# A fourth place for probabilities, and rows of maxima and contexts read by ScalarE and GpSimd instead of VectorE

## The chip, the cores and the metric

The kernel runs on one core of a Trainium2 chip. The metric is the device time of one execution in microseconds (us), as the median of several runs. The engines are TensorE (PE, with its weight loads as PEld), VectorE (DVE), ScalarE (ACT), GpSimd (POOL) and the queue of SyncE (SP), which issues transfers. They run side by side and wait for each other through semaphores; each takes its own instructions in order.

## The reference

A sequence of 2048 tokens with 256 features goes through four residual steps: attention a, an expert layer, attention b, and the same expert layer again.

```
x = x + attn_a(layernorm(x))      # 16 heads of 16 features, causal, linear position bias
x = x + ffn(layernorm(x))         # 64 experts, the best 8 a token, and a shared expert with a gate
x = x + attn_b(layernorm(x))      # keys and values through a latent of 64 features, causal
x = x + ffn(layernorm(x))
# in both attentions:
scores = q k^T (+ bias), / sqrt(16), causal;  w = softmax(scores);  ctx = w v;  out = ctx Wo + bo
```

Everything is computed in 32-bit floats. The change concerns the softmax and the contexts of both attentions, and the place of two weights of the expert layer.

## The kernel before

**The core of an attention.** After the projections, each attention layer runs its core (`attention` in each engine's program, after the projections). The 16 heads go in four groups of four (G = 4, GH = 4), the queries in four blocks of 512 (NB = 4). BLOCKS (L44) is the order of the 16 blocks: group after group, blocks upwards in the first three groups and downwards in the last. The core does for every block:

- *Maxima* ("max" items). TensorE multiplies queries by keys into one of three PSUM banks (`max_banks`, NMAX = 3, used in turn), 512 columns at a time (L1617, with the causal cut added at L1623), and VectorE reduces each bank to a maximum per row (L2076, L2082). A block with number b takes 8 + 16b to 10 + 16b such items, 136 in a group. At the end VectorE takes the maximum over the chunks, negated (`neg_max`, L2092).
- *Turn.* TensorE transposes the 128 x 16 negated maxima into a bank of maxima (L1631). VectorE casts them to their high part (L2102) and subtracts that for the low part (L2104). SP then writes both as extra rows into the queries' operand (L952, four transfers), so that the scores' matmul subtracts the maximum by itself. The scores of the block wait for these transfers (L1639).
- *Scores* ("qk"). The unit is 128 keys by up to 512 queries for four heads. TensorE makes the scores in two pairs (L1645) into two double banks (`exp_banks`), and ScalarE takes the exponential of each pair (L1287) into `probs`, which has NP = 3 places, one for a unit. On the diagonal GpSimd cuts the triangle (L1125). A block b has 4(b + 1) units.
- *Sums* ("pv"). TensorE multiplies the probabilities by the values (L1659), accumulating over the block's units in one further bank. The values carry a column of ones, so the denominators come along. ScalarE copies the result out (`sums`, L1296).
- *Context* ("ctx"). TensorE transposes the sums into a bank of maxima (L1671), and VectorE takes the reciprocals of the denominators (L2114) and multiplies (L2118) into `context`. In the last group the contexts are then transposed again (L1680), split into two parts (L1303, L2129) and projected (L1482).

**What sets the order.** A planner in Python, `core_plan` (L128), writes down one list of items before the kernel is built, and every engine walks that list, picking its own part. It keeps a clock for TensorE, VectorE, ScalarE and GpSimd with a fixed cost for each item (a reduction 152 + 512/0.96 ns, a turn 600 and a context 720 ns of VectorE, an exponential 170 + 0.832 ns an element of ScalarE), and always takes the item that could start first. A score may be planned only when the product of the unit NP before it has been. A turn is placed behind the first two maxima of the next block (L138). The next group's operands are loaded once the scores of the group before the last have been made (L960).

**Semaphores.** `max_free` counts every bank of maxima that VectorE has read; TensorE waits for the count before it writes a bank again (`max_bank`, L1575), and so do SP in front of the row transfers (L949) and in front of the experts' weights (L837).

**Memory.** The core's tiles and those of the expert layer lie over each other. The router's weights `g_raw` and the shared expert's `sh_weights` are loaded at the end of the core (L835, L836) into places 1 and 0 of `fetched` (L575, L576), which the experts use only later.

## Time and profile before

| | us |
|---|---|
| median of three runs | 1960.78 |
| lowest and highest of them | 1959.51, 1972.94 |
| the profiled execution: its own time | 1972.84 |
| its span, first to last instruction | 1970.3 |
| TensorE, VectorE, ScalarE, GpSimd busy in the span | 1697.0, 1437.4, 1117.9, 683.5 |
| granted clock of TensorE, mean | 0.880 |

The median is what counts; the rows below come from the one profiled execution, whose time stands near the highest of the three runs. In the profile a group of instructions is a line of the program with an engine and an operation. "Busy" is its time in work, "mean" the duration of one, and "idle before" the time that the engine stood still just ahead of it, with what ended that. An idle engine is not a loss in itself: it matters where another one waits for what it does next.

### The profile page before, as it was taken

To read this page: it belongs to the slowest core of one execution; us is meant where nothing else is said; L and a number is where in the kernel's file an instruction comes from. 1 tells how busy PE (TensorE), PEld (TensorE's weight loads), DVE (VectorE), ACT (ScalarE), POOL (GpSimd) and SP (SyncE) were. 2 spreads that over 40 slices of the span, in tenths; PEclk is the share of its full clock that TensorE was granted. 3 is DMA by queue.
4 is the path that set the end of the run, shared out by engine and by line. 5 is a ranking of instruction groups with operands and counts; after the bars stand their busy time and mean duration, and the time that the engine had idled before them with its cause. 6 is when DMAs were issued, how large, how long until landed. Compare 5 with 4: busy or idle time off the path is not lost.

```text
span 1970.3 us, 36352 instructions
## 1 busy us (share of the span) xinstructions
PE 1697.0 (86%) x12410; PEld 1048.7 (53%) x12410; DVE 1437.4 (73%) x3081; ACT 1117.9 (57%) x1975; POOL 683.5 (35%) x764
## 2 busy tenths in 40 slices
PE   6899999999978798987788999999998777989810
PEld 5545444445556677775334454544455566777710
DVE  5678889887477764886547789898774778558843
ACT  2145757567556667764232557575675567777610
POOL 6000101001247546545660001010012575664466
PEclk9678989889979989998985779897899899999965
DMA  6540120300075656665853203021001655666643
GB/s 235 170 70 2 28 41 18 50 1 2 26 269 159 182 166 195 207 197 184 247 172 62 41 1 55 13 43 24 1 2 36 261 171 185 195 199 207 199 151 117
DMA packets 127905, 225.94 MB, mean 115 GB/s; under 512 B 15364, under 2 KB 91028, under 8 KB 123444
## 3 DMA queue, kind: packets, MB, share of 16 engines
q1 hardware_dynamic: 103152, 156.49, 26.3%
q0 software_dynamic: 24576, 67.14, 12.6%
q8 instruction: 105, 1.72, 0.4%
q14 instruction: 72, 0.59, 0.1%
HBM read 124.20 MB, written 98.84 MB: 113 GB/s over the span
## 4 chain that ended last, share of the span: by engine, by line
PE 56%; DVE 13%; DMA 10%; issue 7%; POOL 6%; ACT 4%; SPq 1%; DVEq 0%; ACTq 0%; POOLq 0%
PE late_banks L1659 14%; PE late_banks L1617 11%; PE exp_banks L1645 8%; PE late_banks L1449 6%; PE exp_banks L1466 6%; POOL ring_t L1043 4%; DMA ring_t<-token_rows,index_t 3%; DVE chunk_max_t L2076 3%; DVE inter_t L1957 3%; DMA ring_t<-expert_rows,rows_of_t 2%; DMA expert_rows<-outs_t 2%; PE late_banks L1424 2%; POOL ring_t L1038 2%; PE late_banks L1482 2%; PE late_banks L1623 2%
## 5 line engine op out<-in xcount | busy, mean ns | idle before, releaser
L1287 ACT ACTIVATE probs_t<-exp_banks 128x1024 f32<-128x1024 f32 (+3 forms) x640 | 539.0, 896 | 326.4 <-PE exp_banks L1645 323.6
L2076 DVE TENSOR_REDUCE chunk_max_t<-late_banks 128x1 f32<-128x512 f32 (+1 forms) x960 | 602.0, 682 | 105.9 <-PE late_banks L1617 87.2
L1125 POOL TENSOR_SCALAR_AFFINE_SELECT probs_t<-probs_t 128x512 f32<-128x512 f32 x128 | 81.5, 637 | 814.2 <-ACT probs_t L1287 814.2
L1659 PE MATMUL late_banks<-probs_t,values_t 128*32 128x512 f32 (+3 forms) x2560 | 325.0, 583 | 1.9 <-POOL probs_t L1125 1.1
L1449 PE MATMUL late_banks<-tokensT_t,fetched_t 128*128 x2048 | 300.9, 292 | 10.1 <-ACT fetched_t L1191 5.0
L1043 POOL DMA_INDIRECT ring_t<-expert_rows,rows_of_t x256 | 244.4, 955 | 186.3 <-DVE x_sb_t L1975 126.3
L1038 POOL DMA_INDIRECT ring_t<-token_rows,index_t x256 | 251.8, 984 | 132.0 <-PE late_banks L1424 77.9
L1957 DVE TENSOR_TENSOR inter_t<-late_banks,silu_t 64x256 f32<-64x256 f32 x512 | 217.4, 425 | 86.5 <-ACT silu_t L1208 74.5
L1449 PEld LDWEIGHTS late_banks<-tokensT_t,fetched_t 128*128 128x128 f32 x2048 | 256.8, 197 | 40.8 <-issue 21.3
L1617 PE MATMUL late_banks<-contextT_t,Qp_t 50*128 50x512 f32 (+7 forms) x640 | 236.5, 516 | 8.2 <-DVE chunk_max_t L2076 2.1
L1466 PE MATMUL exp_banks<-fetched_t,inter_t 64*128 64x128 f32 x2048 | 186.9, 302 | 40.9 <-DVE inter_t L1957 39.7
L1617 PE MATMUL late_banks<-Kp_t,Qp_t 50*128 50x512 f32 (+7 forms) x640 | 215.8, 471 | 2.1 <-DVE chunk_max_t L2076 1.5
L1191 ACT ACTIVATE fetched_t<-weights_t 128x384 f32 x320 | 158.9, 519 | 66.9 <-PE exp_banks L1466 57.5
L1975 DVE SCALAR_TENSOR_TENSOR x_sb_t<-ring_t,row_top_t,x_sb_t 128x256 f32<-128x256 f32 x256 | 122.8, 480 | 96.2 <-DMA ring_t<-expert_rows,rows_of_t 91.9
L1617 PEld LDWEIGHTS late_banks<-contextT_t,Qp_t 50*128 50x128 f32 (+1 forms) x640 | 116.3, 221 | 130.9 <-DVE chunk_max_t L2076 102.6
L1466 PEld LDWEIGHTS exp_banks<-fetched_t,inter_t 64*128 64x128 f32 x2048 | 137.3, 190 | 84.2 <-DVE inter_t L1957 62.9
L1617 PEld LDWEIGHTS late_banks<-Kp_t,Qp_t 50*128 50x128 f32 (+1 forms) x640 | 103.9, 203 | 133.9 <-DVE chunk_max_t L2076 100.0
L1214 ACT ACTIVATE outs_t<-exp_banks 128x512 f32<-128x512 f32 x256 | 150.6, 588 | 40.4 <-PE exp_banks L1466 21.1
L1645 PE MATMUL exp_banks<-Qp_t,contextT_t 52*128 52x512 f32 (+7 forms) x640 | 149.5, 442 | 13.9 <-DMA Qp_t<-neg_lo_t 9.9
L1645 PE MATMUL exp_banks<-Qp_t,Kp_t 52*128 52x512 f32 (+7 forms) x640 | 142.2, 422 | 7.5 <-ACT probs_t L1287 5.3
L1623 PE MATMUL late_banks<-cut_t,ident_t 64*128 64x128 bf16 (+1 forms) x1024 | 128.8, 230 | 0.0
L1424 PE MATMUL late_banks<-ident_t,ring_t 128*128 128x128 f32 x512 | 99.6, 292 | 31.3 <-DMA ring_t<-token_rows,index_t 25.9
(225 smaller groups left out, 1839.7 us busy)
## 6 DMA issues: line engine op xcount, KB each, us to landing
expert_rows<-outs_t SPq DMA_DIRECT2D x256, 256.0 KB
weights_t<-in_experts SPq DMA_DIRECT2D x8, 1728.0 KB, 13.7
Qp_t<-q_rows SPq DMA_DIRECT2D x12, 768.0 KB
weights_t<-in_experts SPq DMA_DIRECT2D x4, 2112.0 KB, 9.6
q_rows<-part_hi_t SPq DMA_DIRECT2D x16, 512.0 KB, 3.5
k_rows<-part_hi_t SPq DMA_DIRECT2D x16, 512.0 KB, 4.4
Kp_t<-k_rows SPq DMA_DIRECT2D x8, 768.0 KB
q_rows<-part_lo_t SPq DMA_DIRECT2D x16, 256.0 KB, 4.6
```

What stands on the lines that cost most here:

```text
L1038: pool.indirect_dma_start(ring[:, slot, :], None, token_rows[f][:, :], bass.IndirectOffsetOnAxis(ap=index[h][:, n:n + 1], axis=0))\
L1043: pool.indirect_dma_start(ring[:, slot, :], None, expert_rows[f][h][:, :], bass.IndirectOffsetOnAxis(ap=rows_of[:, t, k:k + 1], axis=0))\
L1191: act.activation(fetched[:, n % NFETCH, blk, :], weights[:, bass.ds(fetches[n][blk], EW)], ACT.Copy)\
L1287: act.activation(probs[:, e % NP, 2 * p:2 * p + 2, off:QB], exp_banks[sq % 2][:, :, off:QB], ACT.Exp, scale=D ** -0.5).then_inc(exp_done, 1)
L1449: last = pe.matmul(bank[:, blk * P:(blk + 1) * P], fetched[:, n % NFETCH, blk, k * P:(k + 1) * P], tokensT[:, bass.ds(starts_of[n][blk] + ...
L1466: last = pe.matmul(down_bank(n, side)[:, blk * P:(blk + 1) * P], inter[rows, n % 2, blk * P:(blk + 1) * P], fetched[rows, n % NFETCH, blk, ...
L1617: last = pe.matmul(bank[:, begin:end], Qp[s][rows, p, t * P:(t + 1) * P], Kp[s][rows, p, c * QB:c * QB + end - begin], start=True, stop=c < b)
L1623: last = pe.matmul(bank[:, end - P + a * HALF:end], ident16[rows, a, :], cut16[rows, a, a * HALF:P], start=False, stop=a == 1)
L1645: last = pe.matmul(exp_banks[sq % 2][:, hh, off:QB], Kp[s][rows, p, j * P:(j + 1) * P], Qp[s][rows, p, b * QB + off:(b + 1) * QB], start=T ...
L1659: last = pe.matmul(pv_banks[n % NPV][32 * h:32 * h + 32, off:QB], values[:, j, GH * g + h, :], probs[:, e % NP, h, off:QB], start=(j == 0) ...
L1957: dve.tensor_tensor(inter[side * EI:(side + 1) * EI, n % 2, :], up, silu[0:EI, n % 2, :], ALU.mult)\
L2076: op = dve.tensor_reduce(chunk_max[:, b, p, chunk_row(r), chunk_col(b, r, c)], bank[:, 0:n].rearrange("q (p k) -> q p k", p=len(parts)), A ...
```

## The change

1. `probs` gets four places (NP = 4). The planner and all waits that depend on NP follow.
2. Turns: ScalarE copies the transposed maxima twice, into `neg_hi` (rounded to the high part) and into the new tile `neg_all`. GpSimd subtracts the one from the other into `neg_lo`. VectorE has no part in a turn any more, and SP waits for GpSimd's `neg_low` instead of `max_free`.
3. Contexts of the first three groups: ScalarE copies the transposed sums with their denominators from the bank into the new `ctx_turned`. Three banks of maxima later (SCALE_BEHIND = 3) an item "scale" follows in the plan: VectorE takes the reciprocals from SBUF, and GpSimd multiplies into `context`. The contexts of the last group stay as they were.
4. Banks of maxima read by ScalarE are counted by a new semaphore `max_eased`; `slot_freed` tells which semaphore and count belong to an item.
5. The planner charges turns to ScalarE (480 ns) and GpSimd (550), contexts of three groups to ScalarE (420), and scales to VectorE (180) and GpSimd (1000).
6. The router's and the shared expert's weights go to place 2 of `fetched`, and SP waits for all scaled contexts before it loads them.

```diff
-NP = 3
+NP = 4
+SCALE_BEHIND = 3
+def by_scalar(item):
+    return item[0] == "turn" or item[0] == "ctx" and item[1] < G - 1
 # core_plan
         elif kind == "turn":
             issue = pe = whole(start + TURN)
-            dve = max(dve, pe + SIGNAL) + 600
-            max_bank_free[uses % NMAX] = dve + 50
+            act = max(act, pe + SIGNAL) + 480
+            max_bank_free[uses % NMAX] = act + 50
             uses += 1
-            turned[item[1:]] = dve + ROWS_BACK
+            pool = max(pool, act + 50) + 550
+            turned[item[1:]] = pool + ROWS_BACK
...
         elif kind == "ctx":
             issue = pe = whole(start + CTX)
-            dve = max(dve, pe + SIGNAL) + 720
-            max_bank_free[uses % NMAX] = dve + 50
+            if by_scalar(item):
+                act = max(act, pe + SIGNAL) + 420
+                max_bank_free[uses % NMAX] = act + 50
+                to_scale.append((uses + SCALE_BEHIND, ("scale", *item[1:]), act + 50))
+            else:
+                dve = max(dve, pe + SIGNAL) + 720
+                max_bank_free[uses % NMAX] = dve + 50
+                contexts_at["ctx", item[2]] = dve + 50
             uses += 1
...
+        if to_scale and uses > to_scale[0][0]:
+            _, scale, there = to_scale.pop(0)
+            plan.append(scale)
+            dve = max(dve, there) + 180
+            pool = max(pool, dve + 50) + 1000
 # tiles
+        neg_all = tile("neg_all", [GH * TPB, 2, P], F32, core)
+        ctx_turned = tile("ctx_turned", [P, 2, TPB * GH, D + 1], F32, core)
+        inv_turned = tile("inv_turned", [P, 2, TPB * GH], F32, core)
-        sh_weights = fetched[:, 0, 0, :]
-        g_raw = fetched[:, 1, 0, 0:KC * GC]
+        sh_weights = fetched[:, 2, 0, :]
+        g_raw = fetched[:, 2, 1, 0:KC * GC]
 # SP
+            sp.wait_ge(ctx_scaled, (f + 1) * SCALES)
             sp.dma_start(g_raw, A["router"]).then_inc(g_in, 16)
...
-                    sp.wait_ge(max_free, layer * MU + mu_of["turn", g, b] + 1)
+                    sp.wait_ge(neg_low, n + 1)
 # GpSimd
+                    if item[0] == "turn":
+                        n = block_no(layer, item[1], item[2])
+                        pool.wait_ge(neg_high, n + 1)
+                        pool.wait_ge(*slot_freed(layer, item))
+                        pool.tensor_tensor(neg_lo[:, n % 2, :], neg_all[:, n % 2, :], neg_hi[:, n % 2, :].bitcast(F32),
+                                           ALU.subtract).then_inc(neg_low, 1)
+                    elif item[0] == "scale":
+                        _, g, b = item
+                        n = scale_no(layer, g, b)
+                        pool.wait_ge(inv_ready, n + 1)
...
+                        pool.tensor_tensor(out.rearrange("p t (h d) -> p t h d", h=GH),
+                                           ctx_turned[:, n % 2, :, 0:D].rearrange("p (t h) d -> p t h d", h=GH),
+                                           inv.broadcast_to([P, TPB, GH, D]), ALU.mult).then_inc(ctx_scaled, 1)
 # ScalarE
+                    elif item[0] == "turn":
...
+                        act.wait_ge(max_product, mu + 1)
+                        if n >= 2:
+                            act.wait_ge(neg_in, 64 * (n - 1))
+                        act.activation(neg_hi[:, n % 2, :], bank, ACT.Copy).then_inc(neg_high, 1)
+                        act.activation(neg_all[:, n % 2, :], bank, ACT.Copy).then_inc(max_eased, 1)
+                    elif item[0] == "ctx" and by_scalar(item):
...
+                        act.wait_ge(max_product, mu + 1)
+                        if n >= 2:
+                            act.wait_ge(ctx_scaled, n - 1)
+                        act.activation(ctx_turned[:, n % 2, :, :],
+                                       max_banks[mu % NMAX].rearrange("p (t r) -> p t r", r=2 * D)[:, :, 0:D + 1], ACT.Copy)\
+                            .then_inc(max_eased, 1)
 # TensorE
             def max_bank(n):
                 if n >= NMAX:
-                    pe.wait_ge(max_free, n - NMAX + 1)
+                    layer, at = (n - NMAX) // MU, (n - NMAX) % MU
+                    pe.wait_ge(*slot_freed(layer, slot_items[at]))
 # VectorE
-                    elif item[0] == "turn":
...
-                        dve.tensor_copy(neg_hi[:, n % 2, :], bank).then_inc(neg_high, 1)
-                        dve.wait_ge(neg_high, n + 1)
-                        dve.tensor_tensor(neg_lo[:, n % 2, :], bank, neg_hi[:, n % 2, :].bitcast(F32), ALU.subtract)\
-                            .then_inc(max_free, 1)
+                    elif item[0] == "scale":
+                        n = scale_no(layer, item[1], item[2])
+                        dve.wait_ge(*slot_freed(layer, ("ctx", *item[1:])))
+                        dve.reciprocal(inv_turned[:, n % 2, :], ctx_turned[:, n % 2, :, D]).then_inc(inv_ready, 1)
+                    elif item[0] == "ctx" and not by_scalar(item):
```

## Rows read from the trace of the kernel before

**Rows 1.** Busy time by stretch: length, PE, PEld, DVE, ACT, POOL, granted clock, DMA.

```profile
60.00:476.00 416.00, 402.41 (x2846) 195.67 (x2848) 351.68 (x606) 246.67 (x296) 33.12 (x52) 0.86 0.19 36
...
1040.00:1475.00 435.00, 422.75 (x2955) 202.25 (x2955) 358.35 (x624) 258.13 (x308) 35.07 (x56) 0.85 0.15 24
...
178.43:280.10 101.67, 101.24 (x790) 49.04 (x790) 89.87 (x157) 69.08 (x84) 10.19 (x16) 0.94 0.21 33
```

**Rows 2.** Groups of the first core (60 to 530 us).

```profile
L2076 DVE TENSOR_REDUCE chunk_max_t<-late_banks 128x1 f32<-128x512 f32 (+1 forms) x480 | 300.8, 682 | 49.3 <-PE late_banks L1617 40.0 <-PE late_banks L1623 7.9
L1287 ACT ACTIVATE probs_t<-exp_banks 128x1024 f32<-128x1024 f32 (+3 forms) x320 | 269.5, 896 | 167.9 <-PE exp_banks L1645 166.6
```

**Rows 3.** ScalarE in order of time: start, duration, work, [idle before <-releaser]; gaps.

```profile
280.10 4.06 ACT L1287 ACTIVATE probs_t<-exp_banks 128x1024 f32<-128x1024 f32 x4 [11.22 <-PE exp_banks L1645]
...
382.08 3.87 ACT L1287 ACTIVATE probs_t<-exp_banks 128x1024 f32<-128x1024 f32 x4 [11.19 <-PE exp_banks L1645]
...
426.78 3.87 ACT L1287 ACTIVATE probs_t<-exp_banks 128x1024 f32<-128x1024 f32 x4 [6.35 <-PE exp_banks L1645]
```

**Rows 4.** VectorE and ScalarE in a running stretch, in order of time.

```profile
257.39 1.89 DVE L2076 TENSOR_REDUCE chunk_max_t<-late_banks 128x1 f32<-128x512 f32 x3 [0.24 <-PE late_banks L1617]
259.52 1.89 DVE L2076 TENSOR_REDUCE chunk_max_t<-late_banks 128x1 f32<-128x512 f32 x3 [0.24 <-PE late_banks L1617]
...
257.64 1.94 ACT L1287 ACTIVATE probs_t<-exp_banks 128x1024 f32<-128x1024 f32 x2 [0.20 <-PE exp_banks L1645]
```

**Rows 5.** Groups of the whole run: VectorE's part in turns and contexts.

```profile
L2118 DVE TENSOR_TENSOR context_t<-late_banks,inv_den_t 128x256 f32<-128x256 f32 x32 | 13.6, 424 | 1.1
...
L2104 DVE TENSOR_TENSOR neg_lo_t<-late_banks,neg_hi_t 16x128 fp32r<-16x128 f32 x32 | 8.9, 279 | 1.1
...
L2102 DVE CAST neg_hi_t<-late_banks 16x128 fp32r<-16x128 f32 x32 | 8.7, 271 | 6.5 <-PE late_banks L1631 6.5
...
L2114 DVE RECIPROCAL inv_den_t<-late_banks 128x16 f32<-128x16 f32 x32 | 8.1, 254 | 36.8 <-PE late_banks L1671 36.8
```

**Rows 6.** Groups of the whole run: ScalarE's copies from PSUM.

```profile
L1201 ACT ACTIVATE tokensT_t<-late_banks 128x256 f32<-128x256 f32 x256 | 90.8, 377 | 47.2 <-PE late_banks L1424 45.7
...
L1303 ACT ACTIVATE contextT_t<-late_banks 128x512 fp32r<-128x512 f32 x16 | 8.7, 595 | 9.9 <-PE late_banks L1680 9.8
```

**Rows 7.** Groups of the whole run: GpSimd's operations.

```profile
L1125 POOL TENSOR_SCALAR_AFFINE_SELECT probs_t<-probs_t 128x512 f32<-128x512 f32 x128 | 81.5, 637 | 814.2 <-ACT probs_t L1287 814.2
...
L1009 POOL TENSOR_TENSOR x_sb_t<-x_sb_t,outs_t 128x512 f32<-128x512 f32 x16 | 24.1, 1504 | 8.1 <-ACT outs_t L1153 7.7
...
L1016 POOL TENSOR_TENSOR inter_t<-ring_t 128x256 f32<-128x256 f32 x16 | 14.2, 890 | 36.3 <-ACT ring_t L1165 36.3
```

**Rows 8.** All engines in order of time: the turn of a block.

```profile
274.58 0.38 PE L1631 MATMUL late_banks<-ident_t,neg_max_t 128*16 128x128 f32 x1
...
275.43 0.27 DVE L2102 CAST neg_hi_t<-late_banks 16x128 fp32r<-16x128 f32 x1
...
276.04 0.51 SPq L952 DMA_DIRECT2D Qp_t<-neg_hi_t  x1
```

**Rows 9.** The twelfth context on VectorE, and SP's load for the router.

```profile
421.45 0.25 DVE L2114 RECIPROCAL inv_den_t<-late_banks 128x16 f32<-128x16 f32 x1
...
496.55 0.36 SPq L835 DMA_DIRECT2D fetched_t<-in_router  x1
```

**Rows 10.** VectorE and ScalarE round a diagonal, in order of time.

```profile
209.50 9.96 DVE L2076 TENSOR_REDUCE chunk_max_t<-late_banks 128x1 f32<-128x512 f32 x16 [0.25 <-PE late_banks L1617]
...
215.42 2.64 ACT L1287 ACTIVATE probs_t<-exp_banks 128x1024 f32<-128x1024 f32 x3 [1.29 <-PE exp_banks L1645]
...
220.30 0.26 DVE L2114 RECIPROCAL inv_den_t<-late_banks 128x16 f32<-128x16 f32 x1 [0.83 <-PE late_banks L1671]
```

**Rows 11.** Who waited for whom, 60 to 480 us: total, times, longest.

```profile
PEld late_banks L1617 <- DVE chunk_max_t L2076: 103.2, 155, 1.7
...
PEld exp_banks L1645 <- DMA Qp_t<-neg_lo_t: 11.0, 7, 5.9
```

More of the change, by code:

```diff
@@ L162, in core_plan @@
     pv_bank_free = 0.0
+    to_scale = []
     def width(b, j):
@@ L246, in core_plan @@
             issue = pe = whole(start + CTX)
-            dve = max(dve, pe + SIGNAL) + 720
-            max_bank_free[uses % NMAX] = dve + 50
+            if by_scalar(item):
[6 more added lines that the diff above has]
+                contexts_at["ctx", item[2]] = dve + 50
             uses += 1
-            if g == G - 1:
-                contexts_at["ctx", item[2]] = dve + 50
         elif kind == "turn_ctx":
@@ L633, in build @@
         sums_out = sem("sums_out")
+        neg_low = sem("neg_low")
         inv_done = sem("inv_done")
+        inv_ready = sem("inv_ready")
+        ctx_scaled = sem("ctx_scaled")
         ctx_high = sem("ctx_high")
@@ L760, in build, with slot_freed, wait_slots, scale_no @@
         MU = len(mu_of)
+        slot_items = list(mu_of)
+        freed_no = {}
+        for item in slot_items:
+            freed_no[item] = sum(by_scalar(i) == by_scalar(item) for i in freed_no)
+        MS = sum(by_scalar(item) for item in slot_items)
+        def slot_freed(layer, item):
+            if by_scalar(item):
+                return max_eased, layer * MS + freed_no[item] + 1
+            return max_free, layer * (MU - MS) + freed_no[item] + 1
+        def wait_slots(engine, layers):
+            engine.wait_ge(max_free, layers * (MU - MS))
+            engine.wait_ge(max_eased, layers * MS)
+        SCALES = (G - 1) * NB
+        def scale_no(layer, g, b):
+            return layer * SCALES + BLOCKS.index((g, b))
         PV = len(e_of) // 2
@@ L1299, in attention @@
                                 keep_turned(layer, place)
+                    elif item[0] == "turn":
+                        n = block_no(layer, item[1], item[2])
+                        mu = layer * MU + mu_of[item]
+                        bank = max_banks[mu % NMAX][0:GH * TPB, 0:P]
+                        act.wait_ge(max_product, mu + 1)
[5 more added lines that the diff above has]
+                        n = scale_no(layer, item[1], item[2])
+                        mu = layer * MU + mu_of[item]
+                        act.wait_ge(max_product, mu + 1)
[4 more added lines that the diff above has]
+                            .then_inc(max_eased, 1)
                     elif item[0] == "turn_ctx":
@@ L1677, in attention @@
                         bank = max_bank(layer * MU + mu_of[item])
-                        pe.wait_ge(max_free, layer * MU + mu_of["ctx", G - 1, b] + 1)
+                        pe.wait_ge(ctx_scaled, (layer + 1) * SCALES)
+                        pe.wait_ge(*slot_freed(layer, ("ctx", G - 1, b)))
                         for t in range(TPB):
@@ L1687, in attention @@
                         bank = max_bank(layer * MU + mu_of[item])
-                        pe.wait_ge(max_free, layer * MU + mu_of["turn_ctx", 2 * i // TPB, KC - 1] + 1)
+                        pe.wait_ge(*slot_freed(layer, ("turn_ctx", 2 * i // TPB, KC - 1)))
                         pe.wait_ge(wpost_split, 2 * (layer + 1))
@@ L1692, in attention @@
                 router(layer, 1)
-                pe.wait_ge(max_free, (layer + 1) * MU)
+                wait_slots(pe, layer + 1)
             pe.wait_ge(ident_ready, 1)
@@ L2084, in attention @@
                         if number == len(bank_items(b)) - 1:
-                            dve.wait_ge(max_free, mu + 1)
+                            dve.wait_ge(*slot_freed(layer, item))
                             if bn >= 2:
@@ L2121, in attention @@
                         if (g, b) == BLOCKS[-1]:
-                            dve.wait_ge(max_free, layer * MU + mu_of["project", TPB - 1] + 1)
+                            dve.wait_ge(*slot_freed(layer, ("project", TPB - 1)))
                             statistics(phase, 1)
@@ L2141, in attention @@
                         if i % 2:
-                            dve.wait_ge(max_free, mu + 1)
+                            dve.wait_ge(*slot_freed(layer, item))
                             if i // 2 != 1:
```

16 lines of the change are left out of this document (6 added, 10 removed).

## The prediction

> **What bounds the kernel now.** The change touches only the core of the two attention layers, so I first split the span by stage. The stretch from 60 to 476 us in the first layer, from the first maxima to the end of the second-last block's, holds 416.00 us, of which VectorE is busy 351.68 and ScalarE 246.67; the same stretch of the second layer reads almost alike [rows 1]. TensorE shows 402.41 us busy, but matmuls that stand in a queue count as busy there, so that number bounds nothing. A middle stretch of 101.67 us, from one group's largest block to the next one's, holds 89.87 us of VectorE and 69.08 of ScalarE; the next starts at 280.10 and lasts 101.98 [rows 1, 3]. The reader is to see that VectorE has some 12 us of slack in a group and ScalarE more than 30.
>
> The groups of the first core say what VectorE does: 480 reductions of maxima in 300.8 us [rows 2], one every 0.63 us back to back. ScalarE's exponentials come to 269.5 us, with 166.6 us idle for scores that TensorE had not made. Where that idleness lies is seen in ScalarE's order of time [rows 3]: long gaps of 11.22, 11.19 and 6.35 us, and four more in the first group, each ending with the first exponentials of a block; inside a block gaps of about 0.2 us are the rule. So there are two regimes. In a **gap** the scores of the next block wait for its last maximum, nothing but maxima runs, and VectorE sets the pace. In a **running stretch** one unit of scores (two exponentials) takes 2.13 us, with VectorE 1.89 us busy of it and 0.24 idle, ScalarE 1.94 busy and 0.20 idle [rows 4]. Both are within about a tenth of full, and both idle pieces end with a matmul: TensorE's order is the pace.
>
> **The change, part by part.**
>
> *Taken from VectorE.* The 32 turns lose a cast of 271 ns and a subtraction of 279 ns [rows 5]: 0.55 us each, 16 in a layer, 8.8 us. Twelve of a layer's 16 contexts lose a reciprocal of 254 ns and a product of 424 ns: 8.1 us. Twelve reciprocals from SBUF come back. The trace has none; between nothing and the 254 ns from PSUM, I take the latter as the nearest row: 3.0 us. Net 13.9 us in a layer, 27.8 us in both.
>
> *Given to ScalarE.* Copies from PSUM take 377 ns for 256 elements a partition and 595 ns for 512 [rows 6], so 0.85 ns an element on 0.16 us. A copy of 128 is about 0.27 us, one of 4 x 4 x 17 = 272 about 0.39 us. Two for each turn and one for each of twelve contexts make 16 x 0.54 + 12 x 0.39 = 13.3 us in a layer. In a gap this is covered by ScalarE's own idleness; in a running stretch only by the 0.20 us a unit, and if that is used up it delays exponentials.
>
> *Given to GpSimd.* Its tensor-tensor operations take 890 ns for 256 elements and 1504 ns for 512 [rows 7], so 0.28 us and 2.4 ns an element: 0.58 us for the low part of the maxima, 0.89 us for a context. That is 20 us in a layer on an engine busy 33.12 us of 416 [rows 1]; I cost it at nothing for throughput; its cover goes only where a triangle cut (637 ns, x128) stands behind it and TensorE waits for that cut. If every one of the 24 scales in both layers did that, 21 us would go; the planned place three banks behind makes it rare, since cuts come four to a block. The Trainium skill, page "GPSIMD Engine Reference", section "Engine selection", speaks against the move: an elementwise operation on two tensors is about twice as slow there as on VectorE, and the trace agrees, with 890 ns against 424 for a product of 128 x 256 [rows 5, 7]. By that rule alone the move loses about a factor of two on these operations, some 10 us in a layer; by the rows it loses nothing while GpSimd has the time and nobody waits.
>
> *The chain of a turn.* Today TensorE's transposition starts at 274.58 and takes 0.38 us, the cast starts at 275.43 behind two maxima, and behind cast and subtraction the first row transfer is issued at 276.04 [rows 8]: 1.08 us after the end of the transposition. Afterwards: two copies (0.54) and the subtraction (0.58) plus two handovers, about 1.2 to 1.3 us with ScalarE idle, as in every gap. I count it as even there. SP issues the same four transfers, behind the new semaphore of GpSimd instead of VectorE's.
>
> *The router's loads.* They move to the third fetch slot and now stand behind a wait for all twelve scaled contexts. The load was issued at 496.55; the last of the twelve contexts was on VectorE at 421.45, 75 us before [rows 9]. The wait is over long before SP gets there: nothing.
>
> *The fourth place.* It lets scores run one unit further ahead. In a running stretch of full units ScalarE is never seen waiting for a place, so nothing. Round a block's diagonal ScalarE idles up to 1.29 us at a time, but there VectorE reduces 16 chunks in 9.96 us without a break [rows 10], so a faster ScalarE mostly meets a busy VectorE. The first idle time of VectorE after it is 0.83 us, in front of a context. Bounds: nothing, and those 0.83 us at the 16 diagonals of both layers that run beside maxima in the middle of a group, 13 us. I take nothing, because the unbroken row of VectorE stands nearest.
>
> *The sum.* Seven of a layer's turns and six of its twelve contexts fall into gaps by their times. There VectorE's relief counts in full: 7 x 0.55 + 6 x 0.424 = 6.4 us. The other nine turns and six contexts relieve VectorE by 7.5 us and load ScalarE by 9 x 0.54 + 6 x 0.39 = 7.2 us in stretches in which both are within a tenth of full; between nothing and 7.5 I take a third, 2.5 us, since ScalarE absorbs about a tenth of each unit and the maxima moved forward cost TensorE time too. That is 8.9 us in a layer, **18 us in both**. The profiled execution took 1972.84 us around a span of 1970.3, so it would come to 1955; it stands 12 us above the median of 1960.78, which I take as spread between runs. Against the median: **1943 us**, 0.9% less.
>
> **The rivals.**
>
> *More than that* (1920 us). The order of the work is planned with VectorE's costs, and the plan loses 600 ns a turn and 720 a context from that engine. If the plan packs maxima into running stretches so that the gaps shrink by the whole relief, 27.8 us go, with the fourth place up to 13 more: 1920. For it: 12 us of gap in every group to shrink. Against it: in a running stretch VectorE already idles 0.24 us a unit [rows 4], which is time that TensorE, not VectorE, withholds.
>
> *Nothing happens* (1961 us). TensorE's order is the pace, VectorE's relief becomes idle time, and ScalarE's 13 us come back as later exponentials. For it: the reductions waited for TensorE 40.0 us in the first core [rows 2]. Against it: weight loads of the maxima waited for VectorE's reductions 103.2 us there [rows 11].
>
> *Slower* (about 1985 us). A turn or a context holds one of the three banks of maxima until ScalarE has read it, and TensorE stops in order at the third next bank; the scores and products behind that instruction stop too. VectorE clears the other two banks in 2 x 0.63 = 1.25 us and then runs dry. If ScalarE has two exponentials (1.94 us) in front of its copies (0.54 us), the bank comes back after 2.48 us, 1.2 us late. At the 30 turns and contexts of both layers outside the gaps that is 37 us, against 2 x 6.4 us won in the gaps: 24 us slower. It decides where ScalarE has on average more than about 1.1 us of work in front, as 30 x (1.1 + 0.54 - 1.25) is what the gaps give. For it: ScalarE's idle time in a running stretch is 0.20 us, so there is nearly always an exponential in front. Against it: the plan counts ScalarE's queue before it places the next item, and can put scores and products where a bank is not back.
>
> *A longer chain* is the small form of it: GpSimd's subtraction delays the rows of each block. TensorE waits for row transfers 11.0 us in the first core's window [rows 11]; with 0.3 us more at seven gaps a layer it costs 4 us. By the Trainium skill, page "GPSIMD Engine Reference", section "Engine selection", an estimate of twice VectorE's 0.28 us for the subtraction gives the same size. I count it with "nothing happens".
>
> **How the numbers follow.** My forecast, 10 to 27 us less, has 0.42; more than that 0.22; nothing, with the longer chain, 0.22; slower 0.14. About 1% either way (19.6 us) is what a measurement of this kernel tells from no change. Of the forecast's 0.42 about 0.18 lies beyond 1%, and of "more" nearly all, 0.21: faster 0.39. Of "slower" 0.13 lies beyond 1%. The rest, 0.48, is within. The range goes from 1918 (the end of "more") to 1975 (into the nearer part of "slower", and the spread of 12 us seen between runs); outside lie about 0.06 below and 0.11 above.
>
> **What would show it.** VectorE's busy time in a core stage falls by about 14 us and ScalarE's rises by about 13; the gaps of 11.2 us become 7 to 9; the period of a group goes from 101.8 to about 99.5. The step of the banks is right if hardly any weight load of maxima waits for ScalarE's copies; if such waits come to more than 10 us a layer, "slower" is under way. If VectorE's idle time in the core grows by what its work shrinks, "nothing" has it. Gaps that vanish altogether, or gaps between blocks on ScalarE that close, would mean that I undervalued the plan and the fourth place.

## The result, and the profile after

The changed kernel takes **2011.19 us** (median of 10 runs, 1999.7 to 2036.16); the kernel before, run beside it, takes 1967.9 us (1957.11 to 1980.25). The ratio is **1.021, with a 95% interval from 1.0167 to 1.0252**: slower by some 2%, where 1943 us and a range of 1918 to 1975 had been forecast. The profiled execution took 2000.41 us around a span of 1998.7. Medians, here and below, are of all runs, while ratios leave out the runs more than 1.5% above the fastest of their kernel.

Busy time by stretch in the changed kernel (length; PE, PEld, DVE, ACT, POOL; granted clock; DMA). The lines answer to [rows 1]; the last two are the periods of a group, from the first exponentials of its largest block to those of the next:

```profile
60.00:476.00 416.00, 395.85 (x2730) 190.52 (x2729) 331.96 (x549) 247.35 (x325) 46.49 (x78) 0.84 0.19 36
1040.00:1490.00 450.00, 431.49 (x2899) 209.90 (x2898) 346.22 (x574) 261.38 (x343) 46.93 (x79) 0.81 0.17 28
172.78:284.75 111.97, 108.29 (x790) 53.18 (x790) 87.03 (x145) 72.38 (x96) 14.32 (x24) 0.87 0.18 30
284.75:394.91 110.16, 105.00 (x756) 49.78 (x756) 87.11 (x145) 72.36 (x97) 14.31 (x24) 0.89 0.20 31
```

VectorE has less to do: 87.03 us in a period where it had 89.87. ScalarE has more, 72.38 for 69.08, and GpSimd 14.32 for 10.19. Yet the two periods, 101.67 and 101.98 us before [rows 1, 3], have become 111.97 and 110.16, and TensorE's clock in the first of them has gone from 0.94 to 0.87.

The groups of the first core (60 to 540 us) say what the moved instructions cost (busy us, mean ns | idle before them and who ended it):

```profile
L1177 POOL TENSOR_TENSOR context_t<-ctx_turned_t,inv_turned_t 128x256 f32<-128x256 f32 x12 | 7.5, 621 | 93.5 <-DVE inv_turned_t L2177 93.5
L1169 POOL TENSOR_TENSOR neg_lo_t<-neg_all_t,neg_hi_t 16x128 fp32r<-16x128 f32 x16 | 7.2, 447 | 151.9 <-ACT neg_all_t L1368 151.9
...
L1375 ACT ACTIVATE ctx_turned_t<-late_banks 128x272 f32<-128x272 f32 x12 | 4.8, 398 | 11.1 <-PE late_banks L1750 10.9
...
L1367 ACT ACTIVATE neg_hi_t<-late_banks 16x128 fp32r<-16x128 f32 x16 | 4.1, 259 | 33.9 <-PE late_banks L1710 33.9
...
L1368 ACT ACTIVATE neg_all_t<-late_banks 16x128 f32<-16x128 f32 x16 | 4.0, 250 | 0.0
...
L2177 DVE RECIPROCAL inv_turned_t<-ctx_turned_t 128x16 f32<-128x16 f32 x12 | 2.9, 243 | 0.0
```

ScalarE's copies are near what was worked out, GpSimd's operations shorter. New is that GpSimd stood 93.5 us in front of its twelve products of contexts, waiting for VectorE's reciprocals. Its queue is in order, so whatever stands behind a product waits too. Who waited for whom, 60 to 480 us (total, times, longest), beside [rows 11]:

```profile
PEld late_banks L1696 <- DVE chunk_max_t L2156: 102.4, 160, 1.7
...
DVE chunk_max_t L2156 <- PE late_banks L1696: 58.4, 91, 5.8
...
PEld exp_banks L1724 <- DMA Qp_t<-neg_lo_t: 9.7, 7, 5.6
...
PE late_banks L1738 <- POOL probs_t L1185: 5.9, 2, 3.0
...
PEld late_banks L1696 <- ACT neg_all_t L1368: 0.8, 1, 0.8
```

Hardly a weight load waits for ScalarE's copies (0.8 us for the maxima's, 0.3 for the contexts'), so the bank of maxima is not held up. What is new is the fourth line: TensorE's products waited 5.9 us for GpSimd's triangle cut, twice, up to 3.0 us. One of the two in order of time, without the weight loads and the maxima:

```profile
214.66 0.66 PE L1750 MATMUL late_banks<-ident_t,sums_t 128*128 128x128 f32 x4
...
215.36 0.40 ACT L1375 ACTIVATE ctx_turned_t<-late_banks 128x272 f32<-128x272 f32 x1 [0.72 <-PE late_banks L1750]
...
215.79 1.89 DVE L2156 TENSOR_REDUCE chunk_max_t<-late_banks 128x1 f32<-128x512 f32 x3 [0.80 <-PE late_banks L1696]
...
217.59 0.24 DVE L2177 RECIPROCAL inv_turned_t<-ctx_turned_t 128x16 f32<-128x16 f32 x1
217.92 0.62 POOL L1177 TENSOR_TENSOR context_t<-ctx_turned_t,inv_turned_t 128x256 f32<-128x256 f32 x1 [4.96 <-DVE inv_turned_t L2177]
218.49 1.22 POOL L1185 TENSOR_SCALAR_AFFINE_SELECT probs_t<-probs_t 128x512 f32<-128x512 f32 x2
...
219.27 1.43 PE L1738 MATMUL late_banks<-probs_t,values_t 128*32 128x384 f32 x8 [2.97 <-POOL probs_t L1185]
...
221.57 0.38 ACT L1347 ACTIVATE probs_t<-exp_banks 128x256 f32<-128x256 f32 x1 [4.78 <-PE exp_banks L1724]
```

The context of block (0,3) is copied by 215.76. Its reciprocal stands on VectorE behind three reductions and comes at 217.59. GpSimd, which reached the context's product early, stood 4.96 us and did it at 217.92, and only then the cuts of block (1,0), whose exponentials were there. TensorE's product stood 2.97 us in front of them, and ScalarE 4.78 us for the scores queued behind that product. Three microseconds are not ten; the clock is where to look for the rest. The same place in slices of 5 us (the column behind POOL is the granted clock):

```profile
215.00:220.00 5.00, 2.03 (x18) 0.98 (x16) 2.05 (x4) 1.27 (x3) 1.80 (x3) 0.94 0.00 0
220.00:225.00 5.00, 5.00 (x31) 2.67 (x26) 1.89 (x3) 2.32 (x3) 0.64 (x1) 0.50 0.01 3
225.00:230.00 5.00, 5.00 (x46) 4.27 (x42) 3.37 (x5) 3.61 (x4) 0.00 (x0) 0.50 0.00 0
230.00:235.00 5.00, 5.00 (x25) 2.32 (x23) 2.02 (x3) 1.94 (x2) 0.00 (x0) 0.50 0.00 0
235.00:240.00 5.00, 5.00 (x35) 2.20 (x34) 3.61 (x7) 3.59 (x7) 0.63 (x1) 0.85 0.00 0
```

Behind the stall the clock falls from full (2.4 GHz) to half (1.2 GHz) and stays there from 220 to 235 us. It happens in front of the first blocks of the second and third group, in both layers: four times in a run.

Why just there: the planner charges a cut to GpSimd when it places the block's scores, and puts the context's product behind it. GpSimd's program issues the cut at the place of the block's product of probabilities, which comes later in the list, so there the context goes first. The plan believed in an order that the program does not have.

### The profile page after: what moved, and what is told of

Its sections match the earlier page's. It is cut to its first block, busy times and chain, and to the rows that moved or that the text cites. A ratio compares the mean times of both kernels' runs of the same rounds, so it can differ in the third digit from the quotient of the medians.

```text
span 1998.7 us, 36442 instructions
## 1 busy us (share of the span) xinstructions
PE 1710.1 (86%) x12410; PEld 1056.1 (53%) x12410; DVE 1415.7 (71%) x2993; ACT 1139.0 (57%) x2063; POOL 709.2 (35%) x820
## 4 chain that ended last, share of the span: by engine, by line
PE 60%; DVE 11%; DMA 10%; POOL 8%; issue 7%; ACT 3%; SPq 1%; DVEq 0%; ACTq 0%; POOLq 0%
PE late_banks L1738 15%; PE late_banks L1696 13%; PE exp_banks L1724 8%; PE late_banks L1527 6%; PE exp_banks L1544 6%; DMA ring_t<-token_rows,index_t 4%; POOL ring_t L1088 4%; POOL ring_t L1083 3%; DVE inter_t L2037 2%; DMA ring_t<-expert_rows,rows_of_t 2%; DVE chunk_max_t L2156 2%; PE late_banks L1560 2%; PE late_banks L1702 2%; DMA expert_rows<-outs_t 2%; PE late_banks L1502 2%
## 5 line engine op out<-in xcount | busy, mean ns | idle before, releaser
L1696 PE MATMUL late_banks<-contextT_t,Qp_t 50*128 50x512 f32 (+7 forms) x640 | 239.9, 525 | 10.8 <-DVE chunk_max_t L2156 4.0
L1724 PE MATMUL exp_banks<-Qp_t,contextT_t 52*128 52x512 f32 (+7 forms) x640 | 158.1, 456 | 8.2 <-DMA Qp_t<-neg_lo_t 7.5
L1724 PE MATMUL exp_banks<-Qp_t,Kp_t 52*128 52x512 f32 (+7 forms) x640 | 150.6, 439 | 6.2 <-ACT probs_t L1347 3.4
L2027 DVE COPY fetched_t<-weights_t 128x384 f32 x192 | 82.5, 430 | 59.6 <-PE exp_banks L1544 54.5
## 6 DMA issues: line engine op xcount, KB each, us to landing
weights_t<-in_experts SPq DMA_DIRECT2D x8, 1728.0 KB, 13.9
```

The costliest lines, as they stand in the source:

```text
L1696: last = pe.matmul(bank[:, begin:end], Qp[s][rows, p, t * P:(t + 1) * P], Kp[s][rows, p, c * QB:c * QB + end - begin], start=True, stop=c < b)
L1724: last = pe.matmul(exp_banks[sq % 2][:, hh, off:QB], Kp[s][rows, p, j * P:(j + 1) * P], Qp[s][rows, p, b * QB + off:(b + 1) * QB], start=T ...
```

## The experiments

Ratios are to the kernel before, run beside each, with 95% intervals. The **order theory**: a late cut costs some 10 us, by the stall and the clock behind it, four times. Rivals: ScalarE's load; the fourth place; GpSimd's late cut without the clock.

**Cuts in the planned order** (in the changed kernel; with this it is called the mended kernel below):

```diff
-                    if item[0] == "pv" and item[3] >= TPB * item[2]:
-                        _, g, b, j, _ = item
+                    if item[0] == "qk" and item[4] == 1 and item[3] >= TPB * item[2]:
+                        _, g, b, j, _, _ = item
```

> The changed kernel, except that GpSimd issues a triangle's cut at the place where its second exponential stands in the plan, not where its product stands; so the product of a context no longer goes ahead of the cuts of the next group's first block. Every other engine's order is the same. Order theory: the two stalls of about 3 us a layer at the first blocks of the second and third group vanish, the granted clock stays at 1.00 there (220 to 230 us reads 0.50 in the changed kernel), the period of a group falls from 111 to about 101 us, and four times 10 us come back: 1955 to 1972 us, 0.985 to 1.003 of the kernel before. ScalarE theory (its 13 us more a layer delay the exponentials and hold the banks of maxima): nothing changes, 1.015 to 1.025. Place theory (the fourth place for probabilities gives an order of the work that is worse by itself): nothing changes either, 1.015 to 1.025.

Measured: 1968.9 us, 0.9986 (0.9964 to 1.0008). Busy time by stretch, the place of the stall and the two periods:

```profile
215.00:220.00 5.00, 4.80 (x39) 2.16 (x36) 4.33 (x8) 3.69 (x6) 1.81 (x3) 1.00 0.00 0
220.00:225.00 5.00, 5.00 (x44) 2.32 (x42) 4.95 (x9) 4.58 (x7) 1.69 (x4) 1.00 0.02 5
225.00:230.00 5.00, 5.00 (x45) 2.78 (x42) 4.20 (x8) 3.27 (x7) 2.15 (x4) 1.00 0.00 0
181.18:285.28 104.10, 103.46 (x790) 50.10 (x790) 86.62 (x145) 71.99 (x96) 14.35 (x24) 0.91 0.21 33
285.28:387.15 101.87, 100.03 (x756) 46.43 (x756) 86.63 (x145) 72.06 (x97) 14.34 (x24) 0.94 0.22 33
```

The clock stays at 1.00 from 215 to 230, and the periods fall to 104.10 and 101.87. One edit on GpSimd alone takes the loss away, while ScalarE's load and the fourth place are still there. The two periods of the first layer shrink by 7.9 and 8.3 us, those of the second by 8.5 and 8.7: 33 us in one profile of each. The ratios are some 2.2% (44 us) apart, but the two profiled executions only 22.5 us (2000.41 and 1977.88), as the first group of this one took 103.15 us up to its largest block (from 78.03 us on, at a clock of 0.68) for 95.93 (from 76.85 us on, at 0.77). So where the other 11 us of the 44 lie, one profile of each does not tell.

The clock was either 1.00 or 0.50, so a mean of 0.87 over 111.97 us is some 29 us at half clock, and 0.91 over 104.10 some 19. If half of such time is lost, the 10 us between them cost 5 of the 7.9 us, as an estimate from these rows.

**Three places** (`NP = 3` in the changed kernel):

> The changed kernel with three places for probabilities instead of four. Order theory: in its plan the contexts' products of the blocks (0,3) and (1,3) still stand directly ahead of the next cuts, so the stalls stay: 2000 to 2015 us, 1.015 to 1.03 of the kernel before. Place theory: the loss goes with the place, 0.98 to 1.005. ScalarE theory: as the changed kernel, 1.015 to 1.025.

Measured: 2017.44 us, 1.0248 (1.0213 to 1.0284). The stalls (four of 2.97 us) and the loss stay, so it is not the place.

**Turns alone moved, contexts left on VectorE**, and **contexts alone moved, turns left on VectorE**:

```diff
-    return item[0] == "turn" or item[0] == "ctx" and item[1] < G - 1
+    return item[0] == "turn"                            # turns alone
+    return item[0] == "ctx" and item[1] < G - 1         # contexts alone
```

> The changed kernel with all contexts left on VectorE as in the kernel before; the turns go through ScalarE and GpSimd. GpSimd has no product of a context any more, so nothing but a short subtraction can stand ahead of a cut. Order theory: no stall in front of the cuts, 1945 to 1968 us, 0.985 to 1.002 of the kernel before. ScalarE theory: 8.6 of the 13.3 us a layer stay with ScalarE, so about two thirds of the loss stay: 1.010 to 1.017. Place theory: 1.015 to 1.025.

> The changed kernel with the turns left on VectorE as in the kernel before; the contexts of three groups go through ScalarE and GpSimd. Order theory: the stalls stay, and the gaps between blocks keep the cast and the subtraction on VectorE: 2000 to 2020 us, 1.015 to 1.03 of the kernel before. ScalarE theory: only 4.7 of the 13.3 us a layer stay, a third of the loss: 1.005 to 1.010. Place theory: 1.015 to 1.025.

Measured: turns alone 1976.8 us, 1.0052 (1.0012 to 1.0092); contexts alone 2004.01 us, 1.0168 (1.0134 to 1.0201). The contexts bring the loss, though they give ScalarE the smaller load. Turns alone come out a little slower than the order theory said (upper end 1.002); that half per cent is not explained. With contexts alone TensorE's product stood only 1.95 us for the cut, up to 225.97 us, and yet the clock was at half for some 14 us:

```profile
225.00:230.00 5.00, 4.04 (x29) 2.62 (x29) 1.31 (x3) 0.24 (x1) 1.99 (x4) 0.57 0.01 3
230.00:235.00 5.00, 5.00 (x40) 2.88 (x38) 2.99 (x6) 3.04 (x4) 0.00 (x0) 0.50 0.00 0
235.00:240.00 5.00, 5.00 (x30) 2.19 (x22) 2.52 (x5) 3.02 (x4) 0.00 (x0) 0.56 0.00 0
```

**A late cut in the kernel before.** The first cut of the blocks (1,0) and (2,0) is done six times ahead of the one that counts:

```diff
+                        for again in range(6 if g in (1, 2) and b == 0 and j == 0 else 0):
+                            pool.affine_select(out=triangle, in_=triangle, ...).then_inc(recut, 1)
+                            recuts += 1
+                            pool.wait_ge(recut, recuts)
```

> The kernel before, in which GpSimd does the first cut of the blocks (1,0) and (2,0) of each layer seven times over, so that this cut comes 6 x 0.64 = 3.8 us later; nothing else is changed, ScalarE and VectorE have their old work. Order theory: four late cuts in the whole run cost what they cost in the changed kernel, some 10 us each, because TensorE stands for about 3 us and then runs at half clock for some 15 us: 30 to 45 us more, 1.015 to 1.023 of the kernel before. Plain-wait rival (a late cut costs the time that it is late and no more): 4 x 3 = 12 us, 1.004 to 1.008. ScalarE and place theories: a late cut at four places is not what costs, 1.000 to 1.004.

Measured: 1988.73 us, 1.0103 (1.0056 to 1.0151), between the two theories. By stretch:

```profile
220.00:225.00 5.00, 2.54 (x11) 0.91 (x12) 0.00 (x0) 0.00 (x0) 2.69 (x5) 0.72 0.00 0
225.00:230.00 5.00, 5.00 (x48) 2.85 (x47) 4.32 (x8) 3.10 (x5) 1.27 (x2) 0.94 0.00 0
178.06:285.38 107.32, 103.10 (x790) 49.92 (x790) 90.16 (x157) 69.08 (x84) 13.91 (x22) 0.91 0.20 32
285.38:393.23 107.85, 102.50 (x756) 47.09 (x756) 90.12 (x157) 69.09 (x84) 13.92 (x22) 0.91 0.21 32
```

Each of the two periods is 5.7 to 5.9 us longer than in [rows 1, 3]. TensorE's product stood 3.92 us for the cut, longer than in the changed kernel, and the clock was 0.72 for 5 us and back at 0.94. So a late cut at these places does slow the kernel, but its clock part was smaller here: over the periods the clock is 0.91, where it was 0.94 and the changed kernel had 0.87 and 0.89. What makes the half clock last 15 us behind one stall and a few behind another is open; the length of the stall does not tell it (1.95 and 2.97 us with a long one, 3.92 with a short one).

**The stall filled.** The late cut of the changed kernel stays; TensorE does 24 matmuls for nobody in front of the waiting product:

```diff
...
+                        if g in (1, 2) and (b, j) == (0, 1):
+                            pe.wait_ge(exp_done, scored)
+                            for k in range(24):
+                                ...
+                                pe.matmul(exp_banks[scored % 2][:, k % 2, :], Qp[g % 2][rows, 0, 0:P],
+                                          Kp[g % 2][rows, 0, 0:QB], start=True, stop=True)
```

> The changed kernel, in which TensorE does 24 matmuls of 512 columns for nobody ahead of the product that waits for the late cut (second unit of the blocks (1,0) and (2,0)); they take up about the 3 us of the stall. The late cut itself stays. Clock part of the order theory: the granted clock stays at 1.00 behind the stall, and only the 3 us themselves are lost: the period of a group falls from 111 to 104 to 106 us, 20 to 30 us come back, 1.005 to 1.012 of the kernel before. Plain-wait rival (the 10 us come from what queues behind the late product, not from the clock): nothing comes back, 1.015 to 1.025.

Measured: 1989.18 us, 1.009 (1.0055 to 1.0125). By stretch:

```profile
215.00:220.00 5.00, 4.37 (x40) 3.39 (x39) 2.05 (x4) 1.27 (x3) 1.80 (x3) 1.00 0.00 0
220.00:225.00 5.00, 5.00 (x56) 3.31 (x48) 3.66 (x6) 3.69 (x5) 0.63 (x1) 1.00 0.01 3
172.47:278.17 105.70, 104.42 (x814) 51.75 (x814) 86.61 (x145) 72.02 (x97) 14.29 (x24) 0.94 0.20 32
278.17:383.72 105.55, 103.10 (x780) 48.88 (x780) 86.78 (x145) 72.04 (x96) 14.29 (x24) 0.94 0.22 32
1156.70:1265.83 109.13, 107.46 (x814) 52.80 (x814) 86.59 (x145) 72.03 (x97) 14.29 (x24) 0.91 0.18 31
1265.83:1375.00 109.17, 106.39 (x780) 50.19 (x780) 87.10 (x145) 72.02 (x97) 14.29 (x24) 0.91 0.21 31
```

The cut is as late as before, and the clock stays at 1.00 behind it. The periods of the first layer are 105.70 and 105.55, by 6.3 and 4.6 us shorter than in the changed kernel, those of the second (the last two lines) by 4.7 and 0.9 only: there the clock stayed at half for longer in the gaps, 0.91 over a period for 0.94. Of the 33 us of the four periods 16.5 came back, and of the ratio's 0.0224 (1.021 to 0.9986) 0.012: about half of the loss was clock, and the rest the wait and whatever the matmuls for nobody cost, which this run does not tell apart. The Trainium skill, page "TensorE: Matmul & The Clock Gate", section "HAM oscillation — how this bites in real kernels", tells of a wait, there for a DMA, after which the next piece starts at the low clock, and counts half of the time at low clock as lost. The trace agrees in the first and only in part in the second: 15 us at 0.50 would by that be an estimate of 7.5 us, and 0.9 to 6.3 came back.

**Where the forecast gain went.** With the cuts mended the kernel is even with the one before, although VectorE is relieved. First the term of the sum by itself: mended cuts, three places, and the plan made with the costs of before, so that TensorE's order is exactly the old one:

```diff
-            act = max(act, pe + SIGNAL) + 480
...
+            dve = max(dve, pe + SIGNAL) + 600
```

> The changed kernel with the cuts issued where their exponentials stand in the plan, three places, and the plan made with the costs of the kernel before: TensorE does its work in exactly the order of before, while the turns and twelve contexts a layer are with ScalarE and GpSimd. Relief in the gaps (the forecast's term): seven turns and six contexts a layer shorten the gaps by VectorE's old part, 6.4 us a layer, 13 us in all: 0.990 to 0.996 of the kernel before. TensorE theory (the order of TensorE's work is the pace in the stretches and the chain from the last maximum to the scores in the gaps, so that VectorE's relief turns into idle time): 0.998 to 1.003.

Measured: 1971.44 us, 1.0004 (0.9984 to 1.0025). The turn in front of the second group's largest block, in order of time:

```profile
268.69 0.38 PE L1705 MATMUL late_banks<-ident_t,neg_max_t 128*16 128x128 f32 x1
...
269.11 0.27 ACT L1362 ACTIVATE neg_hi_t<-late_banks 16x128 fp32r<-16x128 f32 x1 [4.66 <-PE late_banks L1705]
...
270.15 0.51 SPq L992 DMA_DIRECT2D Qp_t<-neg_hi_t  x1
...
274.23 4.05 ACT L1342 ACTIVATE probs_t<-exp_banks 128x1024 f32<-128x1024 f32 x4 [4.70 <-PE exp_banks L1719]
```

From the transposition to the exponentials it takes 5.54 us; it took 5.52 before (274.58 to 280.10 [rows 3, 8]). VectorE's cast and subtraction stood behind the block's last maximum, inside this chain, and ScalarE and GpSimd need as long for it: the first row transfer starts 1.08 us behind the end of the transposition, as it did before [rows 8]. What VectorE no longer does there can serve only the maxima behind.

**The fourth place**, alone in the kernel before (`NP = 4`, router's and shared weights moved as in the change), and taken away from the mended one (`NP = 3`):

> The kernel before with a fourth place for probabilities and the router's and shared weights loaded into the third fetch slot; nothing goes through ScalarE or GpSimd. With four places the plan puts 10 instead of 15 maxima into the gaps in front of the blocks (1,3) and (2,3), and 5 instead of 7 in front of (3,3). Gap theory (maxima taken out of a gap save VectorE's 0.63 us each): 12 maxima a layer, 15 us in all: 0.990 to 0.995 of the kernel before. TensorE theory (they cost in a stretch what they save in a gap): 0.997 to 1.003. Place theory (the fourth place itself does the harm of the change): 1.01 or more.

> The changed kernel with the cuts issued where their exponentials stand in the plan and three places for probabilities. Beside the run with the cuts first and four places (0.9986) it gives the worth of the fourth place once no cut is late. The plan puts 17 maxima into the gaps in front of (1,3) and (2,3), where four places leave 14. Gap theory: 7 maxima a layer more, 9 us: 1.002 to 1.006 of the kernel before. TensorE theory: 0.996 to 1.002, as with four places.

Measured: 1965.44 us, 0.9964 (0.9928 to 1.0000), and 1969.32 us, 1.001 (0.9982 to 1.0039), where four places gave 0.9986. The place is worth some 0.4 and 0.2 per cent, either at the edge of what can be told.

**The clock in the gaps.** In both kernels the clock falls to half in a gap and stays there into the next stretch; in the kernel before, in front of the exponentials at 280.10:

```profile
275.00:280.00 5.00, 4.99 (x34) 4.03 (x36) 4.42 (x9) 0.00 (x0) 0.00 (x0) 0.50 0.01 3
```

One matmul for nobody behind each bank of maxima in a gap, in the mended and in the old kernel, then three in the mended one:

```diff
                         last.then_inc(max_product, 1)
+                        if in_gap:      # behind a block's last product, ahead of the next block's first scores
+                            ...
+                            pe.matmul(exp_banks[scored % 2][:, hh, :], Qp[s][rows, p, t * P:(t + 1) * P],
+                                      Kp[s][rows, p, 0:QB], start=True, stop=True)
```

> The changed kernel with the cuts issued where their exponentials stand in the plan (as in the run with the cuts first), and with one matmul of 512 columns for nobody behind each bank of maxima between a block's last product and the next block's first scores, into the bank that those scores overwrite: 218 of them in both layers. Gap theory (the relief of VectorE shortens the gaps from 11 to 5 us, but TensorE's clock falls to half in either and stays there some 13 us, so the gap's price in clock is not shortened): with the clock kept, each gap gives back some 5 us, 7 gaps a layer: 40 to 80 us less than the run with the cuts first, 0.96 to 0.98 of the kernel before. TensorE-work theory (the period is what TensorE's matmuls take at full clock, the half clock lies where VectorE sets the pace anyway): no gain, the extra matmuls cost their 218 x 0.22 = 48 us in part, 1.00 to 1.02.

> The kernel before with the same matmuls for nobody in its gaps, 222 in both layers. Gap theory: the clock is kept here too, and then the longer gaps of this kernel (11 instead of 5 us) count: 30 to 60 us less than before, 0.97 to 0.985, but 10 to 25 us more than the changed kernel with the cuts first and the same matmuls, since the relief of VectorE shows once the clock does not hide it. TensorE-work theory: 1.00 to 1.02, and no difference from the changed kernel with the same matmuls.

> The changed kernel with the cuts issued where their exponentials stand in the plan, and three matmuls of 512 columns for nobody behind each bank of maxima between a block's last product and the next block's first scores, 654 in both layers; with one behind each bank the granted clock still read 0.50 from 280 to 290 us. If three keep the clock at 1.00 there: what the gap costs in clock comes back, 0.96 to 0.985 of the kernel before. If the clock falls all the same, the extra matmuls delay the maxima by some 0.3 us each: 1.01 to 1.04.

Measured: one each 1975.76 us, 1.0025 (0.9992 to 1.0058) and 1977.1 us, 1.0034 (1.0008 to 1.006); three 1956.36 us, **0.9933 (0.9908 to 0.9959)**. With one, by stretch:

```profile
280.00:290.00 10.00, 9.93 (x46) 5.29 (x45) 6.48 (x12) 5.23 (x8) 0.45 (x1) 0.50 0.01 2
178.22:282.88 104.66, 104.04 (x806) 51.54 (x806) 86.65 (x144) 71.91 (x96) 14.34 (x24) 0.92 0.19 33
```

With three:

```profile
270.00:280.00 10.00, 9.45 (x74) 5.03 (x70) 8.21 (x15) 6.11 (x9) 0.45 (x1) 1.00 0.02 4
172.18:272.88 100.70, 99.88 (x832) 49.76 (x830) 86.57 (x144) 71.84 (x96) 14.35 (x24) 1.00 0.22 34
272.88:373.20 100.32, 98.20 (x798) 47.54 (x796) 86.37 (x144) 71.81 (x96) 14.36 (x24) 1.00 0.20 34
```

One matmul did not hold the clock and only cost time; three held it at 1.00 through both periods, which fall to 100.70 and 100.32. The gain is smaller than the gap theory had it: a period is 3.4 and 1.6 us shorter than in the mended kernel and 1.0 and 1.7 us shorter than in the old one, not 5 or more. I take it that VectorE sets the pace in most of a gap: from 270 to 280 us it was busy 8.21 of 10 us. Last, the same three matmuls in the kernel before and in the one with TensorE's old order; TensorE's order is the same in these two, which differ by VectorE's relief:

> The kernel before with three matmuls of 512 columns for nobody behind each bank of maxima in its gaps; VectorE keeps all its old work. The changed kernel with the cuts first and the same matmuls came to 0.9933 of before, with the clock at 1.00 from 90 to 400 us. If the gain is the clock's alone: the same here, 0.990 to 0.997. If it is the relief of VectorE that shows once the clock is kept: 0.998 to 1.005.

> The kernel with the order of before on TensorE, turns and contexts with ScalarE and GpSimd, cuts first (1.0004 of before), and the same three matmuls in the gaps. Beside the kernel before with those matmuls it differs by VectorE's relief of 27.8 us alone, with TensorE's order and the clock alike. TensorE theory: no difference between the two, within 0.3%. VectorE theory: at full clock TensorE has time to spare and the relief counts, 0.4 to 0.9% less than the kernel before with those matmuls.

Measured: 1958.63 us, 0.9924 (0.9898 to 0.9951), and 1956.18 us, 0.9902 (0.9865 to 0.9939). The two periods without the relief:

```profile
179.06:279.18 100.12, 99.09 (x835) 49.95 (x833) 90.12 (x157) 68.87 (x84) 10.16 (x16) 1.00 0.20 34
279.18:379.44 100.26, 98.14 (x801) 47.72 (x799) 90.12 (x157) 68.88 (x84) 10.17 (x16) 1.00 0.21 34
```

and with it:

```profile
177.64:278.09 100.45, 99.39 (x835) 49.91 (x833) 86.68 (x144) 71.73 (x97) 14.37 (x24) 1.00 0.22 34
278.09:378.18 100.09, 97.82 (x801) 47.84 (x799) 86.49 (x144) 71.74 (x96) 14.38 (x24) 1.00 0.20 34
```

The periods are 100.12 and 100.26 us without the relief and 100.45 and 100.09 with it, while VectorE is busy 90.12 and 86.68 us. The relief became idle time, at full clock too. The three kernels with held clock beat both the kernel before and the changed one; among themselves their intervals overlap, and the smallest edit, the old kernel with the matmuls for nobody, lies between the other two.

## Why the prediction was wrong, point by point

- *What bounds*: right for the running stretches. TensorE's order is the pace of the running stretches; the run with TensorE's old order and the two with the clock held show it. The half clock behind each gap, which [rows 1] had in their 0.86, was not asked after.
- *Taken from VectorE*: right in size. A reciprocal from SBUF takes 243 ns where 254 were taken, and a period loses 3.2 us of VectorE (89.87 to 86.62 with the cuts mended), 13 us over four groups, against 13.9.
- *Given to ScalarE*: right in size. 259, 250 and 398 ns, 4.1 + 4.0 + 4.8 = 12.9 us in the first core against 13.3.
- *Given to GpSimd*: **the step that failed.** The durations were overstated (447 and 621 ns against 0.58 and 0.89 us), and that did no harm. The cover was named rightly, a cut behind the product with TensorE waiting for it, and then costed at nothing as rare, since the place is three banks behind. It was rare, 4 of 24 products, but three banks behind is where VectorE's reciprocal stands behind three reductions, so GpSimd waits with its queue closed. The price of the case was taken as the product's own duration, 24 times 0.89 us; it is the wait for its operand, and then the clock: about 8 us, at four places, 33 us where 21 had been the most. GpSimd's order was not followed item by item, which would have shown (0,3) and (1,3) ahead of the next cuts.
- The Trainium skill, page "GPSIMD Engine Reference", section "Engine selection", which was weighed there, speaks of duration. Here a product took 621 ns against 424 on VectorE [rows 5], a factor of 1.5; and turns alone, with no product on GpSimd, lost little. The harm came from the queue, not from the factor.
- *The chain of a turn*: right that it is even, 5.54 against 5.52 us; its 1.2 to 1.3 us came to 1.08.
- *The router's loads* and *the fourth place*, each at nothing: both together in the old kernel gave 0.9964 (0.9928 to 1.0000), a gain of about 7 us, between the bounds of nothing and 13.
- *The sum*: wrong apart from GpSimd as well. Of the 8.9 us a layer nothing came: 1.0004 where 0.990 to 0.996 had been worked out. The 6.4 us of the gaps counted the turns' 0.55 us as a gain on a chain that the same text held to be even; the context's 0.424 us in the gaps did not show either. The 2.5 us of the stretches fell because TensorE sets the pace there, as the first part had said.
- *The rivals*: with the cuts mended, *Nothing happens* is what is left, for its reason. *Slower* had the sign right and the mechanism wrong: waits of maxima for ScalarE's copies came to 0.8 us, not over 10. *More than that* fell: with the cuts mended it takes 11.0 and 10.8 us from the copy of a block's sums to the next largest block's exponentials (274.26 to 285.28, 376.32 to 387.15) where it took 11.8 twice (268.29 to 280.10, 370.29 to 382.08); gaps of 7 to 9 us had been forecast, and these were cut by a microsecond at most.

## What to carry to other kernels

Work that is cheap in an idle engine is priced by what stands behind it in that engine's queue and by when its operands come, not by its duration: follow the queue item by item wherever another engine waits. A planner's order holds only if each engine's program emits its items where the planner charged them. And relief of an engine counts only where that engine ends the wait; a step that is moved inside a chain of equal length relieves nothing.

## What the runs showed of the hardware

A stall of TensorE of 2.97 us cost about 8; the granted clock read 0.50 for 15 us behind it, and 1.00 with the stall filled by matmuls for nobody, which gave back half of the loss. A stall of 1.95 us was followed by some 14 us at half clock, and behind one of 3.92 us in the kernel before the clock came back within some 5 us; why is open. Three extra matmuls behind each bank of maxima in the gaps, whose results nobody reads, held the clock at 1.00 and made the kernel before 0.8% faster, though each takes TensorE's time; one behind each bank left it at 0.50.
